# First batch of an attention and expert kernel: loads in another order, weights split by columns, another order of products, 18 extra matmuls

## The diff under test

The loads of the first batch all move to one queue, in the order tokens, `base` columns of the weights, `v` columns, second half of the tokens, `u` columns, then the small tables. The weights are split into high and low parts in those three column pieces, each with its own semaphore, on ScalarE (high) and on VectorE and GpSimd (low). `xn` of the first batch is evicted from PSUM once by ScalarE (high) and once by VectorE (the full value), where ScalarE did both before. TensorE begins with 18 matmuls on a constant tile whose result is never read; then it transposes the first half of the tokens, does `base` of that half and the first `v` tile, transposes the second half, and does `base` of the second half after the fourth `u` tile. In VectorE's stream the second half's `xn` and the building of the bias row now stand between the first `v` tiles of `stage1`. In GpSimd's stream the two factors for the shortcut come after `stage1`. The diff, cut to its core (renamed semaphores and index changes that follow from it are left out):

```diff
+        def uv_count(c, what, i):
+            if not is_first(c):
+                return 18 * c + (i + 1 if what == "base" else 2 + 2 * i + (1 if what == "v" else 2))
+            if what == "base":
+                return 10 if i else 1
+            return 2 + 2 * i + (0 if what == "v" else 1) + (1 if i >= TH else 0)
+        BASE, VCOLS, UCOLS = slice(2 * E, 2 * E + S), slice(E, 2 * E), slice(0, E)
         W = [ctx.enter_context(nc.psum_tensor(f"W{i}", [P, HALF], f32)) for i in range(4)]
         A = [ctx.enter_context(nc.psum_tensor(f"A{i}", [P, HALF], f32)) for i in range(KE)]
+        def base_bank(c, h):
+            return A[0] if is_first(c) and h else W[h]
+        def turn_bank(c, m):
+            return A[m - 1] if is_first(c) and m >= 2 else W[2 + m % 2]
...
             sp.dma_start(xin[:, 0:2, :], xh_v[0, 0, :, 0:2, :]).then_inc(x0_loaded, 16)
             sp.dma_start(xin[:, 2:TH, :], xh_v[0, 0, :, 2:TH, :]).then_inc(x2_loaded, 16)
+            uvw_v = uvw.rearrange("(k p) n -> p k n", p=P)
+            sp.dma_start(uvw_raw[:, :, BASE], uvw_v[:, :, BASE]).then_inc(uvw_base_loaded, 16)
+            sp.dma_start(uvw_raw[:, :, VCOLS], uvw_v[:, :, VCOLS]).then_inc(uvw_v_loaded, 16)
             sp.dma_start(xin[:, TH:, :], xh_v[0, 1]).then_inc(xin_loaded, 16)
-            sp.dma_start(uvw_raw, uvw.rearrange("(k p) n -> p k n", p=P)).then_inc(uvw_loaded, 16)
+            sp.dma_start(uvw_raw[:, :, UCOLS], uvw_v[:, :, UCOLS]).then_inc(uvw_u_loaded, 16)
+            sp.dma_start(vb_row[:, :], vbias.partition_broadcast(P)).then_inc(vb_loaded, 16)
+            sp.dma_start(cosT[:, :], cos).then_inc(rope_loaded, 16)
+            sp.dma_start(sinT[:, :], sin).then_inc(rope_loaded, 16)
+            sp.dma_start(wrow[:, :], w.partition_broadcast(P)).then_inc(w_loaded, 16)
+            sp.dma_start(ob_row[:, :], obias.partition_broadcast(P)).then_inc(consts_loaded, 16)
+            sp.dma_start(b1c[:, :], b1).then_inc(b_loaded, 16)
+            sp.dma_start(b2c[:, :], b2).then_inc(b_loaded, 16)
             sp.dma_start(ow_raw, ow.rearrange("(k p) n -> p k n", p=P)).then_inc(ow_loaded, 16)
...
+            nc.gpsimd.memset(kn_hi[:, 0, :].bitcast(f32), 1.0).then_inc(dummy_set, 1)
...
+            def uvw_low(k, cols, split):
+                nc.gpsimd.tensor_tensor(uvw_lo[:, k, cols], uvw_raw[:, k, cols], uvw_hi[:, k, cols].bitcast(f32),
+                                        ALU.subtract).then_inc(split, 1)
             normalise(0, 0)
+            pool.wait_ge(uvw_hi_ready, 2)
+            uvw_low(1, VCOLS, v_split)
+            pool.wait_ge(uvw_hi_ready, 3)
+            uvw_low(0, UCOLS, u_split)
             normalise(0, 1)
-            pool.wait_ge(uvw1_hi, 1)
-            nc.gpsimd.tensor_tensor(uvw_lo[:, 1, :], uvw_raw[:, 1, :], uvw_hi[:, 1, :].bitcast(f32),
-                                    ALU.subtract).then_inc(weights_split, 1)
+            uvw_low(1, UCOLS, u_split)
+            pool.wait_ge(rope_loaded, 32)
+            pool.wait_ge(col_loaded, 16)
+            stage1(0, True)
             normalise_once(0, 0)
             normalise_once(0, 1)
-            pool.wait_ge(rope_loaded, 32)
-            pool.wait_ge(col_loaded, 16)
-            pool.wait_ge(consts_loaded, 32)
-            stage1(0, True)
+            pool.wait_ge(consts_loaded, 16)
             stage2(0, True)
...
-            act.dma_start(wrow[:, :], w.partition_broadcast(P)).then_inc(w_loaded, 16)
-            act.dma_start(vb_row[:, :], vbias.partition_broadcast(P)).then_inc(consts_loaded, 16)
-            act.dma_start(ob_row[:, :], obias.partition_broadcast(P)).then_inc(consts_loaded, 16)
-            act.dma_start(cosT[:, :], cos).then_inc(rope_loaded, 16)
-            act.dma_start(sinT[:, :], sin).then_inc(rope_loaded, 16)
-            act.dma_start(b1c[:, :], b1).then_inc(b_loaded, 16)
-            act.dma_start(b2c[:, :], b2).then_inc(b_loaded, 16)
...
+            def xn_first_high(h):
+                for k in range(KH):
+                    m = KH * h + k
+                    if k == 0:
+                        act.wait_ge(tr_done, m + 1)
+                    else:
+                        act.wait_ge(xn_staged, KH * h + 1)
+                    gain, shift = col[:, C_LNW + k:C_LNW + k + 1], col[:, C_LNB + k:C_LNB + k + 1]
+                    nc.scalar.activation(xn_hi[:, k, h * HALF:(h + 1) * HALF], turn_bank(0, m)[:, :], ACT.Identity,
+                                         bias=shift, scale=gain).then_inc(xn0_hi_ready, 1)
...
                 base_half(c, 0)
-                if first:
-                    base_half(c, 1)
-                    act.wait_ge(weights_split, KH)
-                    u_tile(c, 0)
-                else:
+                if not first:
                     o_high(c - 1, 1, KE - 1)
                     u_tile(c, 0)
                     base_half(c, 1)
                 for i in range(TT):
                     v_tile(c, i)
+                    if first and i == 0:
+                        act.wait_ge(u_split, KH)
+                        u_tile(c, 0)
+                        xn_first_high(1)
+                    if first and i == 4:
+                        base_half(c, 1)
                     if i == 0:
                         high(c, 0, q_staged, tq, q_hi, q_hi_ready)
                     if i == 6:
@@ -725,11 +776,11 @@
                         u_tile(c, i)
                     if i == 1:
                         high(c, 0, k_staged, tk, k_hi, k_hi_ready)
-                    if i == 3:
+                    if i == (5 if first else 3):
                         high(c, 1, q_staged, tq, q_hi, q_hi_ready)
                     if i == 5 and not first:
                         anorm(c - 1, 1)
-                    if i == 5:
+                    if i == (7 if first else 5):
...
+            act.wait_ge(uvw_base_loaded, 16)
+            nc.scalar.activation(uvw_hi[:, :, BASE], uvw_raw[:, :, BASE], ACT.Copy).then_inc(uvw_hi_ready, 1)
+            act.wait_ge(uvw_v_loaded, 16)
+            nc.scalar.activation(uvw_hi[:, :, VCOLS], uvw_raw[:, :, VCOLS], ACT.Copy).then_inc(uvw_hi_ready, 1)
             hat(0, 0, TH // 2)
-            act.wait_ge(uvw_loaded, 16)
-            nc.scalar.activation(uvw_hi[:, 0, :], uvw_raw[:, 0, :], ACT.Copy).then_inc(weights_hi, 1)
+            act.wait_ge(uvw_u_loaded, 16)
+            nc.scalar.activation(uvw_hi[:, :, UCOLS], uvw_raw[:, :, UCOLS], ACT.Copy).then_inc(uvw_hi_ready, 1)
             act.wait_ge(col_loaded, 16)
-            for m in range(4):
-                xn(0, m)
+            xn_first_high(0)
             stage1(0, True)
...
+            def xn_first(h):
+                cs = slice(h * HALF, (h + 1) * HALF)
+                for k in reversed(range(KH)):
+                    m = KH * h + k
+                    gain, shift = col[:, C_LNW + k:C_LNW + k + 1], col[:, C_LNB + k:C_LNB + k + 1]
+                    if k:
+                        dve.wait_ge(tr_done, m + 1)
+                    else:
+                        dve.wait_ge(xn0_hi_ready, KH * h + 1)
+                    nc.vector.tensor_scalar(kt[:, k, :], turn_bank(0, m)[:, :], gain, shift, ALU.mult, ALU.add
+                                            ).then_inc(xn_staged, 1)
+                dve.wait_ge(xn_staged, KH * h + 2)
+                for k in range(KH):
+                    dve.wait_ge(xn0_hi_ready, KH * h + k + 1)
+                    nc.vector.tensor_tensor(xn_lo[:, k, cs], kt[:, k, :], xn_hi[:, k, cs].bitcast(f32),
+                                            ALU.subtract).then_inc(xn_ready, 1)
...
+                v_bias(c, 0)
+                rope_q(c, 0)
                 if first:
-                    rope_q(c, 0)
-                    v_bias(c, 0)
-                else:
-                    v_bias(c, 0)
-                    rope_q(c, 0)
+                    xn_first(1)
                 v_bias(c, 1)
                 rope_q_sum(c, 0)
                 v_low(c, 0)
                 if not first:
                     residual(c - 1, 1, 0)
                 low(c, 0, q_hi_ready, tq, q_hi, q_lo, q_ready)
-                rope_q(c, 1)
+                if not first:
+                    rope_q(c, 1)
                 v_low(c, 1)
                 if not first:
                     residual(c - 1, 1, 1)
                 v_bias(c, 2)
+                if first:
+                    bias_row()
                 v_bias(c, 3)
                 v_low(c, 2)
                 if not first:
                     astats(c - 1, 1)
-                rope_q_sum(c, 1)
+                    rope_q_sum(c, 1)
                 v_bias(c, 4)
+                if first:
+                    rope_q(c, 1)
                 v_low(c, 3)
-                low(c, 1, q_hi_ready, tq, q_hi, q_lo, q_ready)
+                if not first:
+                    low(c, 1, q_hi_ready, tq, q_hi, q_lo, q_ready)
                 v_bias(c, 5)
+                if first:
+                    rope_q_sum(c, 1)
                 v_low(c, 4)
```

(125 more changed lines are left out.)

## The computation

```python
x = layernorm(x)                                  # first of two normalisations in a row
xn = layernorm(x) * ln_w + ln_b
uv = silu(xn @ uv_w.T + uv_b)                     # 256 -> 512 + 512 + 128
u, v, base = uv[..., :512], uv[..., 512:1024], uv[..., 1024:]
q, k = rope(base * gamma[0] + beta[0]), rope(base * gamma[1] + beta[1])
kernel = square(relu(q @ k.T / sqrt(128) + bias)) # bias[i, j] = w[j - i + const]
out = (u * (kernel @ v)) @ o_w.T + o_b + x
x = x0 + layernorm(out)                           # x0: the layer's input
# then: layernorm, a 256x256 product, eight experts 256 -> 1024 -> 256, a last product
```

## Where the time went without the edit

| | |
|---|---|
| time, median of 3 | 658.51 us (657.85 to 659.02) |
| span of the profiled execution, first to last instruction | 655.5 us |
| TensorE busy, matmuls | 612.8 us, 93% of the span |
| VectorE busy | 502.8 us, 77% |
| ScalarE busy | 405.1 us, 62% |
| GpSimd busy | 305.5 us, 47% |
| DMA, all queues | 48.49 MB, mean 74 GB/s |

### One profiled run, no edit

The page is one execution under the profiler, slowest core; times in us unless marked ns, Lnnn a source line. Parts: engine busy times, 40 slices in busy tenths (PEclk is TensorE's granted clock), DMA queues, the critical chain, the costliest instruction groups (busy, mean ns, idle before and its releaser), DMA issues.

```text
span 655.5 us, 9840 instructions
## 1 busy us (share of the span) xinstructions
PE 612.8 (93%) x3024; PEld 512.2 (78%) x3024; DVE 502.8 (77%) x919; ACT 405.1 (62%) x694; POOL 305.5 (47%) x343
## 2 busy tenths in 40 slices
PE   1789999999999999999999999999999999999994
PEld 0568888877888877888887888878887877878783
DVE  4799967879867789957788868777677777767765
ACT  2667354666435674526574435588786878778853
POOL 2775402567403765404865002845554544536333
PEclk9999999999999999999999999999999999999998
DMA  8400100204000103001005005243343443444202
GB/s 267 147 11 28 37 1 0 65 0 129 1 1 29 37 0 128 0 0 63 1 32 162 1 2 176 72 154 129 98 128 103 137 146 96 133 126 143 77 0 98
DMA packets 39328, 48.49 MB, mean 74 GB/s; under 512 B 2048, under 2 KB 36352, under 8 KB 39168
## 3 DMA queue, kind: packets, MB, share of 16 engines
q1 hardware_dynamic: 38144, 46.47, 21.7%
q10 hardware_dynamic: 1152, 1.63, 0.9%
HBM read 38.65 MB, written 9.44 MB: 73 GB/s over the span
## 4 chain that ended last, share of the span: by engine, by line
PE 69%; DVE 14%; issue 8%; ACT 4%; POOL 4%; DMA 2%; SPq 0%; DVEq 0%; ACTq 0%; POOLq 0%
PE A L56 15%; PE A L58 14%; PE A L57 14%; PE W L56 7%; PE W L58 7%; PE W L57 7%; DVE kt L1075 2%; DMA u<-in_uvw 2%; PE W L1530 2%; DVE xa_lo L1216 2%; DVE v_lo L1056 2%; DVE kn_lo L1061 1%; ACT kn_hi L674 1%; DVE h_lo L1221 1%; POOL xres L506 1%
## 5 line engine op out<-in xcount | busy, mean ns | idle before, releaser
L674 ACT ACTIVATE kn_hi<-kt 128x512 fp32r<-128x512 f32 x64 | 40.5, 632 | 109.3 <-DVE kt L1075 104.9
L56 PE MATMUL A<-kn_hi,v_lo 128*128 128x512 f32 x256 | 100.4, 392 | 2.3 <-DVE kn_lo L1061 2.1
L58 PE MATMUL A<-kn_hi,v_hi 128*128 128x512 f32 x256 | 99.7, 389 | 0.0
L57 PE MATMUL A<-kn_lo,v_hi 128*128 128x512 f32 x256 | 99.6, 389 | 0.0
L1221 DVE TENSOR_TENSOR h_lo<-h,h_hi 128x512 fp32r<-128x512 f32 x64 | 57.0, 893 | 27.8 <-ACT h L824 27.6
L569 POOL TENSOR_TENSOR w_lo<-w_raw,w_hi 128x512 fp32r<-128x512 f32 x32 | 47.1, 1474 | 65.7 <-ACT w_hi L851 65.7
L823 ACT ACTIVATE h_hi<-A,b1c 128x512 fp32r<-128x512 f32 x64 | 44.8, 699 | 36.0 <-PE A L58 36.0
L1070 DVE SCALAR_TENSOR_TENSOR kt<-W,bias 128x512 f32<-128x512 f32 x64 | 43.8, 685 | 28.4 <-PE W L58 27.8
L56 PEld LDWEIGHTS A<-kn_hi,v_lo 128*128 128x128 f32 x256 | 48.0, 188 | 15.1 <-issue 3.1
L1061 DVE TENSOR_TENSOR kn_lo<-kt,kn_hi 128x512 fp32r<-128x512 f32 x64 | 48.6, 759 | 13.6 <-ACT kn_hi L674 11.4
L56 PE MATMUL A<-xa_hi,w_lo 128*128 128x512 f32 x128 | 52.0, 406 | 6.0 <-DVE xa_lo L1216 5.8
(11 more groups left out here) (183 smaller groups left out, 1761.2 us busy)
## 6 DMA issues: line engine op xcount, KB each, us to landing
w_raw<-in_w SPq DMA_DIRECT2D x16, 1024.0 KB, 5.4
xres<-in_x SPq DMA_DIRECT2D x8, 512.0 KB, 3.5
x_dram<-xres SPq DMA_DIRECT2D x8, 512.0 KB, 2.9
xf<-x_dram SPq DMA_DIRECT2D x16, 256.0 KB, 3.6
xr<-x_dram SPq DMA_DIRECT2D x16, 256.0 KB, 2.8
out<-xr SPq DMA_DIRECT2D x14, 256.0 KB, 2.3
xin<-in_x SPq DMA_DIRECT2D x3, 1024.0 KB, 5.8
u<-in_uvw SPq DMA_DIRECT2D x1, 1152.0 KB, 13.2
```

The costliest lines, as they stand in the source:

```text
L56: nc.tensor.matmul(out, w_lo, x_hi, start=start, stop=False)
L57: nc.tensor.matmul(out, w_hi, x_lo, start=False, stop=False)
L58: return nc.tensor.matmul(out, w_hi, x_hi, start=False, stop=stop)
L674: nc.scalar.activation(kn_hi[:, n % KR, :], kt[:, n % 2, :], ACT.Copy).then_inc(kn_hi_ready, 1)
```

## Forecast, written ahead of the run

It took TensorE as gapless from 43.7 us, the opening as bound by weight load and splits, then VectorE as limiting: 9 us earlier plus about 2 warm, 4 back, net 7 to 8, so 650.8 us, range 645.5 to 655.5.

## Timing with the edit

About level: a run takes 0.21% more time than it did.

The changed kernel takes 658.94 us (median of 20 runs, 657.99 to 659.76) against 657.67 us of the kernel before (20 runs): ratio 1.0021, 95% interval 1.0014 to 1.0027. It is slower by 0.2%, where a gain of 7 to 8 us was forecast. The profiled execution has a span of 656.2 us against 655.5 us.

The account below looks back on a forecast made before the run.

Parts of the forecast that it names:

- 4 us back, since VectorE limits: VectorE's stream behind the first product: second half's xn (2.7 us) and bias row (1.6 us) cost 4 us of the lead.
- The way to a slower time: In-order VectorE stream, bias row's round trip and late GpSimd factors stall the first scores: about 661 us, slower chance 0.08.
- The opening: Work ahead of TensorE's first product: pieces loaded in order of need put that product at about 13 us, 9 us earlier.
- The statistics: With pieces loaded in order of need, the first statistics should end at about 6 us instead of 8.0.
- the first half's normalised tiles: Ahead of the first product: half a normalised tile group takes 1.1 us.
- Warm products: TensorE's first some ten products' matmuls come warm after the dummies, 0.23 us instead of 0.43: about 2 us gained.

## Looking back

### Why the prediction was wrong

**The main cause.** The change brings the first product forward by 7.15 us (15.31 against 22.46 us) and then gives all of it back before 67 us, mostly at two waits that the new order of two in-order streams makes. From the first product to the fourth block of the scores' products it was 43.50 us before and is 51.56 us now, 8.06 us given back; with the two places put right it is 46.46. ScalarE's eviction of the second half of `base` stands behind the fifth `v` tile, and holds VectorE 3.41 us; GpSimd's factors for the shortcut stand behind the second half of `k`, and hold ScalarE 3.9 us between the second and the third high part of the scores. With the eviction moved up alone the kernel took 656.07 us, with the factors moved up alone 656.77, with both 653.40, against 658.94 as changed and 657.8 before. So the two places are worth some 5.7 us together; without them the change is a gain of 4.4 us (ratio 0.9933, 0.9920 to 0.9946).

**The step that failed: "4 us back, since VectorE limits".** The prediction charged VectorE's stream with the amount of work moved into it, the second half's `xn` and the bias row, and took the rest of the lead as kept; 8.06 us were given back. VectorE was busy nearly all of that stretch before, and that was read as a limit by amount. The amounts were too small too: `xn` takes 4.7 us in the changed trace (23.16 to 27.88 us) and the row 2.5, where 2.7 and 1.6 were forecast. But taking the row out of the crowded part again gave about 1 us by the medians (658.05 us) and 0.2 by the trace while the two waits were there, and nothing once they were gone (653.79 against 653.40 us): the time became waiting for the fifth `v` product or for ScalarE. For 5.1 of the 8.06 us what counts is the place of two groups of instructions in the streams of other engines. The order on ScalarE was in the diff, and so was what VectorE waits for behind it; the sum held no term for either of the two waits.

**The way to a slower time was seen, but not priced as likely.** The prediction's sentence on how the time could end slower named the factors behind the second `k` and stalled first scores, with 661 us and a chance of 0.08. That is one of the two waits. From the trace before it could have been priced: GpSimd's two pairs of factors are busy 5.3 us there (19.06 to 24.48 us; 3.1 us in the changed kernel), they would come behind the last piece of `k`, and ScalarE evicts the shortcut straight after the second high part.

**The opening was right in kind and short by 2 us.** The forecast was a first product at 13 us, 9 us earlier; it came 7.15 us earlier. The statistics ended at 5.63 us, even ahead of the 6 forecast. The loss is behind them. In VectorE's stream the first half's normalised tiles stand behind the low part of the weights' `v` columns, whose load lands only at 7.29 us: GpSimd's factors are ready at 7.94, VectorE begins on these tiles at 9.01 and takes 1.68 us for them instead of the 1.1 forecast. So the transposes begin only at 10.79 us, and TensorE then waits 3.46 us for the low part of `xn`. VectorE does the statistics of the second half (1.88 us, 10.61 to 12.49) before it turns, at 12.40, to the first half's `xn`, and the two evictions on it take 1.50 us and the two low parts 1.32 us.

**Warm products: 2 us forecast, about 0.7 us found.** The prediction had ten products' matmuls run at full rate from the start behind the 18 opening ones. The 18 matmuls end at 7.91 us; TensorE is idle 2.88 us, does the transposes in 1.06 us instead of 1.94, is idle 3.46 us, and starts the products at 0.43 us a matmul again, as without them, for eight matmuls. The granted clock of the changed kernel is 0.71 from 10 to 15 us and 0.61 from 15 to 20: part of that at the lower level of 1.2 GHz, after those idle stretches. With both waits removed the kernel took 653.40 us with the 18 matmuls and 654.06 without; counted from the landing of the `v` columns the traces show 0.70 us at the first score, 0.47 of it ahead of the first product. The Trainium skill (TensorE: Matmul & The Clock Gate, "Part 1: The HAM clock gate") says that the clock is either at half or at full rate, and that idleness takes it back to half; the trace agrees, with the steps of 0.43 and 0.23 us, the slow ones behind idle stretches.

**What held.** From the fourth block of the scores' products on, both kernels run alike, so the lead or lag at 62 to 67 us is what the end gets: 0.91 us of lag there and 0.7 us in the span, 4.25 us of lead with both moves and 4.2 us in the span. In the eight profiles it is 589.2 to 589.7 us from that block to the end.

**Not the clock.** In the changed kernel TensorE also steps at 0.43 us for eight matmuls from 52.90 us on. That cost nothing at the end: with the bias row moved alone this block ran at full rate, TensorE then waited 2.20 us instead of 1.14 at the third block, and the fourth came at nearly the same distance from the first product (51.38 against 51.56 us).

**What stays open.** With both waits gone the first product leads by 7.21 us (15.25 against 22.46) and the fourth score block by 4.25, so 3 us are still lost, and what takes them is not shown. There VectorE works without a gap over 0.5 us from the fifth `v` product to the first score (36.33 to 46.28 us). It does the whole second rotation of `q` in this stretch, which before lay mostly ahead of it, and its two-operand instructions take up to 1.78 us there instead of 0.68. A third hold of the same kind shows as well: ScalarE waits 4.7 us, to 29.54, for the first half of `q`, whose sum VectorE makes behind the second half's `xn`, and TensorE waits 1.70 us, to 31.84, for the `u` eviction that stands behind it on ScalarE. That `xn` was not moved by itself, so its amount may count here, and no order that ends this hold was tried, nor one of the products that brings the second half of `base` earlier.

### To carry to other kernels

When work moves inside in-order streams, follow each moved instruction to what waits for it and to what stands behind that waiter; a sum of busy times says nothing of such holds. Here an eviction two tiles too late and 3.1 us of tiny operations behind the wrong tile cost more than the 4.4 us that the change brings without them. A lead at the start is worth only what is left of it at the last point where the limiting engine waits, so compare the start of the same block in both traces, block by block. Matmuls issued only to keep TensorE busy are worth what the trace behind the next wait shows: here the products began at the lower rate with them and without.

### What the runs showed of the hardware

- The same instruction of VectorE can take two and a half times as long when GpSimd works. The low part of `v` (two operands in SBUF, 128x512) takes 0.68 us by itself and 1.75 us at 46.34 us in the changed kernel; it ends 0.6 us behind GpSimd's product with the cosines, which runs from 46.24 to 47.54:

```profile
41.56 2.26 POOL L499 TENSOR_TENSOR tqs<-tqs,sinT 128x512 f32<-128x512 f32 x1 [7.84 <-DVE tqs L1102]
...
46.24 1.30 POOL L515 TENSOR_TENSOR tk<-tk,cosT 128x512 f32<-128x512 f32 x1
```

  The Trainium skill (SBUF — State Buffer, "Who interferes with whom") says that a VectorE instruction with two SBUF inputs contends with a GpSimd one that reads SBUF, that the shared ports are an exclusive lock, and that the order of issue decides who is blocked. The trace agrees: 1.75 us is about the rest of GpSimd's 1.30 and the 0.68, and at 42.00 us, where VectorE's two-operand instructions had begun first (41.40), the low part took 0.68 us and GpSimd's product beside it 2.26.
- The profile's granted clock reads 1.00 ahead of the first long spell of matmuls, though they step at half rate: with both waits removed and without the 18 matmuls it is 1.00 from 15 to 20 us while the matmuls start every 0.43 us. The steps tell the rate there, not that column.
- The same pair of waits of TensorE, 1.46 and 1.50 us before the first block of the scores' products, was followed by steps of 0.43 us in the changed kernel (eight matmuls from 52.90 us) and by full rate when only the factors had been moved. Nor did the length of the pause tell the rate behind the 18 matmuls: after 2.54 us of idle time the transposes took 1.94 us (row moved alone), after 3.29 us 1.06 (both moves and the row).
- GpSimd's powers on tiles of 128x4 take 1.01 to 1.46 us each in the changed kernel, about as much as a 128x512 product there (1.30 us).
